# First loads in order of need, the rest held until they land, matmuls on zeros meanwhile, and the constant tables made later

**Profile.** How to read it: one execution, slowest core, us unless ns; L and a number is a source line. 1 busy time by engine, 2 the same in 40 slices (tenths; PEclk the granted TensorE clock), 3 DMA queues, 4 the chain that set the end, 5 groups by cost and what they waited for, 6 DMA issues and landing times.

```text
span 760.5 us, 22041 instructions
## 1 busy us (share of the span) xinstructions
PE 730.6 (96%) x6334; PEld 603.7 (79%) x6335; DVE 371.7 (49%) x1042; ACT 458.0 (60%) x1012; POOL 413.8 (54%) x474
## 2 busy tenths in 40 slices
PE   4999999999989999999999999999999999999996
PEld 3766666666868888888888888888888887778885
DVE  4777777777773333333343333333333433333566
ACT  4788888887535555454545545455555554665675
POOL 2788889888448887144334343343333442333387
PEclk9999999999999999999999999999999999999999
DMA  7788878787559995643344434443344433544763
GB/s 251 216 266 251 279 235 267 243 270 214 154 186 273 263 262 165 102 71 51 57 67 69 60 54 58 69 69 55 58 60 69 69 48 56 60 59 68 201 161 138
DMA packets 135309, 106.97 MB, mean 141 GB/s; under 512 B 71392, under 2 KB 124640, under 8 KB 135264
## 3 DMA queue, kind: packets, MB, share of 16 engines
q1 hardware_dynamic: 121968, 88.63, 44.6%
q0 software_dynamic: 13296, 17.77, 14.4%
HBM read 50.00 MB, written 42.87 MB: 122 GB/s over the span
## 4 chain that ended last, share of the span: by engine, by line
PE 87%; DVE 3%; issue 3%; ACT 2%; POOL 2%; DMA 2%; SPq 0%; DVEq 0%; POOLq 0%; ACTq 0%
PE bank L685 31%; PE bank L704 30%; PE bank L573 7%; PE bank L564 4%; PE bank L735 4%; PE bank L721 4%; PE bank L639 3%; PE bank L628 2%; DMA region<-token_rows_split 1%; DMA rw<-in_rwT 1%; PE bank L599 1%; PE bank L605 1%; POOL region L1349 1%; DVE region L1125 1%; ACT region L824 1%
## 5 line engine op out<-in xcount | busy, mean ns | idle before, releaser
L790 ACT ACTIVATE region<-bank,b 128x256 f32<-128x256 f32 (+1 forms) x448 | 202.7, 453 | 244.3 <-PE bank L685 191.3
L685 PE MATMUL bank<-region,weights 128*128 128x256 bf16 x2256 | 254.5, 273 | 5.6 <-DMA region<-token_rows_split 3.3
L1125 DVE TENSOR_TENSOR region<-region 128x512 bf16<-128x512 f32 (+1 forms) x224 | 145.7, 650 | 227.8 <-ACT region L777 227.2
L704 PE MATMUL bank<-weights,region 128*128 (+1 forms) x2208 | 251.1, 273 | 1.2 <-DVE region L1125 0.9
L685 PEld LDWEIGHTS bank<-region,weights 128*128 (+1 forms) x2256 | 218.5, 98 | 37.0 <-issue 10.5
L704 PEld LDWEIGHTS bank<-weights,region 128*128 128x128 bf16 x2208 | 213.2, 98 | 30.1 <-DVE region L1125 2.7
L1327 POOL DMA_INDIRECT residual_rows<-region,row_slot x71 | 114.0, 1606 | 129.8 <-DVE region L1167 112.4
L777 ACT ACTIVATE region<-region 128x512 bf16<-128x512 f32 (+1 forms) x224 | 131.7, 588 | 5.5 <-PE bank L704 3.7
L1312 POOL TENSOR_SCALAR row_slot<-mark,const 128x1 int32<-128x1 f32 x71 | 26.2, 374 | 126.2 <-DMA residual_rows<-region,row_slot 83.2
L1296 POOL DMA_INDIRECT slot_rows_split<-region,slot_i x64 | 67.9, 1061 | 18.1 <-issue 14.9
L1255 POOL TENSOR_TENSOR weights<-region,weights 128x1152 f32 (+1 forms) x32 | 76.0, 2374 | 0.0
(11 more groups left out here) (139 smaller groups left out, 614.9 us busy)
## 6 DMA issues: line engine op xcount, KB each, us to landing
region<-in_ffn SPq DMA_DIRECT2D x32, 576.0 KB, 4.3
slot_rows_split<-zero SPq DMA_DIRECT2D x31, 286.5 KB, 4.3
region<-token_rows_split SPq DMA_DIRECT2D x16, 512.0 KB, 6.0
region<-residual_rows SPq DMA_DIRECT2D x27, 256.0 KB, 4.8
region<-in_b SPq DMA_DIRECT2D x40, 128.0 KB, 3.3
region<-in_xT SPq DMA_DIRECT2D x16, 256.0 KB, 4.1
region<-in_x SPq DMA_DIRECT2D x32, 128.0 KB, 4.1
token_rows_split<-region SPq DMA_DIRECT2D x32, 128.0 KB, 3.9
```

Source lines behind the costliest of these rows:

```text
L685: mm = pe.matmul(H[f % 4][:, 0:TILE], weights(part * ALL_W + c * FF + f * P, P), XT[p][:, xpart * KC + c, :], start=(m == 0 and c == 0), s ...
L704: mm = pe.matmul(Y[h][:, 0:D], src[:, f, h * P:(h + 1) * P], w2, start=(f == 0 and part == 0 and src is hh), stop=(f == FC - 1 and src is hl))
L790: act.activation(hf[f // 2 % 2][:, f % 2, columns(n)], H[f % 4][:, 0:width], ACT.Gelu_apprx_tanh, bias=bias).then_inc(s_g, 1)
L1125: dve.tensor_tensor(hl[:, 2 * g:2 * g + 2, columns(n)], hf[g % 2][:, :, columns(n)], hh[:, 2 * g:2 * g + 2, columns(n)], ALU.subtract).the ...
```

**Starting point.**

| what | value |
|---|---|
| time, median of 3 runs | 765.62 us (764.88 to 766.04) |
| the profiled execution | 762.37 us, of which the span is 760.5 us |
| PE busy | 730.6 us (96%) |
| ACT, POOL, DVE busy | 458.0, 413.8, 371.7 us |
| PE busy, 0 to 5 us / 5 to 10 us | 0.00 / 1.47 us |
| PE busy, 13.4 to 20 us / 20 to 40 us | 5.37 / 19.84 us |
| DMA, 5 to 10 us / 20 to 40 us | 301 / 242 GB/s |
| granted TensorE clock | 1.00 in each of these stretches |

**Task.**

```python
q, k, v = split(heads(x @ W_qkv.T))              # 16 heads of 16
q = softmax(q) * 16 ** -0.5;  k = exp(k)
k_sum   = exclusive cumsum over buckets of 64 tokens of sum(k)
context = exclusive cumsum over buckets of k.T @ v
attn = (q @ context) / maximum(q @ k_sum, 1e-6)
x = layernorm(x + attn @ W_out.T)
logits = x @ router_w.T + router_b               # 8 experts
w, idx = top_2(softmax(logits)); w = w / sum(w)
y = ffn(x, shared) + sum over the two experts e: w_e * ffn(x, e)   # 256 -> 1024 (gelu) -> 256
out = layernorm(x + y)
```

**Patch.** SyncE loads x first, then the query part of the projection weights, then their key and value part under a semaphore of its own. It holds all other loads until that last one has landed. TensorE multiplies a tile of zeros (`idle`) 22 times before the first projection, and 8 times between the query projection and the key and value projection of step 0. The key and value weights are split in two halves, the key half first. The router's mean, its centred weights, the guard columns, the token numbers and the zero tile are made by VectorE in `constants()` near the end of step 0, and `project(R0_PS, ...)`, the router part of tile 0, moves into step 1. GpSimd waits for `const` and `b2s` in step 3 and not before step 0.

```diff
+        idle = sb("idle", [P, D], HALF)
         region = sb("region", [P, REGION], F32)
...
+        s_idle, s_wkv = sem("s_idle"), sem("s_wkv")
         s_const, s_wq, s_w0, ld_b2s = sem("s_const"), sem("s_wq"), sem("s_w0"), sem("ld_b2s")
...
         def _(sp):
-            sp.dma_start(wqkv_f, wqkv_d).then_inc(s_wq, 16)
             sp.dma_start(xT[0], xT_d[:, :, 0:TILE]).then_inc(ld_xT[0], 16)
+            sp.dma_start(wqkv_f[:, :, 0:D], wqkv_d[:, :, 0:D]).then_inc(s_wq, 16)
+            sp.dma_start(wqkv_f[:, :, D:3 * D], wqkv_d[:, :, D:3 * D]).then_inc(s_wkv, 16)
+            sp.wait_ge(s_wkv, 16)
             sp.dma_start(const[:], const_d).then_inc(s_const, 16)
...
                     if isinstance(t, int) and t == 0:
-                        sp.wait_ge(s_init, 3)
+                        sp.wait_ge(s_init, 4)
                         sp.dma_start(res_d[N_TOK:N_TOK + 2 * P].rearrange("(h p) n -> p h n", p=P),
...
+            def keep_busy(n):
+
+                for _ in range(n):
+                    pe.matmul(X2B[:, D:2 * D], idle[:, 0:P], idle[:], start=True, stop=True)
+
             def router_weights():
+                pe.wait_ge(s_const, 16)
                 pe.wait_ge(s_rw, 16)
...
                 pe.wait_ge(s_wrows, 16)
+                pe.wait_ge(s_rx, 1)
                 for k in range(KC):
...
                     mm.then_inc(s_attnT, 1)
+                if isinstance(t, int) and t == 1:
+                    pe.wait_ge(s_rwc, 1)
+                    project(R0_PS, 0, D, RW).then_inc(s_r0, 1)
                 if live(t, 0):
...
                     if isinstance(t, int) and t == 0:
+                        keep_busy(8)
                         pe.wait_ge(s_init, 2)
-                    project(KV[:, :], k, RW, RW + 2 * D).then_inc(s_kv, 1)
-                    if isinstance(t, int) and t == 0:
-                        pe.wait_ge(s_rwc, 1)
-                        project(R0_PS, k, D, RW).then_inc(s_r0, 1)
+                        project(KV[:, 0:D], k, RW, RW + D)
+                        pe.wait_ge(s_init, 3)
+                        project(KV[:, D:2 * D], k, RW + D, RW + 2 * D).then_inc(s_kv, 1)
+                        router_weights()
+                    else:
+                        project(KV[:, :], k, RW, RW + 2 * D).then_inc(s_kv, 1)
                 if live(t, 1):
...
                     wait(pe, s_attn, t - 1)
+                    if isinstance(t, int) and t == 1:
+                        pe.wait_ge(s_rwc, 1)
                     for r in range(2):
...
-            pe.wait_ge(s_const, 16)
-            router_weights()
+            pe.wait_ge(s_idle, 1)
+            keep_busy(22)
             pe.wait_ge(s_init, 1)
...
                 wait(act, s_kv, t - 1)
+                if isinstance(t, int) and t == 2:
+                    act.wait_ge(s_r0, 1)
                 act.activation(xs[k % 2][:, 0:KC, :], xT[half_of(k)][:, :, (k % 2) * P:(k % 2 + 1) * P], ACT.Copy)\
...
             split_x(0, 0)
-            act.wait_ge(s_wq, 16)
-            act.activation(wqkv[0][:, :, RW:RW + 2 * D], wqkv_f[:, :, D:3 * D], ACT.Copy).then_inc(s_wqh, 1)
+            act.wait_ge(s_wkv, 16)
+            for j in range(2):
+                act.activation(wqkv[0][:, :, RW + j * D:RW + (j + 1) * D], wqkv_f[:, :, (j + 1) * D:(j + 2) * D], ACT.Copy)\
+                    .then_inc(s_wqh, 1)
             steps_A(act, step)
...
                 return ap.rearrange("p (g h) -> p g h", g=KC)
+
+            def constants():
+
+                dve.wait_ge(s_const, 16)
+                for j in range(2):
+                    for g in range(KC):
+                        dve.tensor_scalar(mc[j][:, g, CW:NW], mask[:, P:CW], GUARD, None, ALU.mult)
+                dve.wait_ge(s_mean, 1)
+                dve.tensor_copy(RB_PS, const[:, C_RB:C_RB + EXPERTS])
+                dve.scalar_tensor_tensor(rwc, MEAN_PS.unsqueeze(1).to_broadcast([P, KC, EXPERTS]), -1.0 / D, rw[:],
+                                         ALU.mult, ALU.add).then_inc(s_r, 1)
+                dve.wait_ge(s_r, 2)
+                dve.tensor_copy(wqkv[0][:, :, D:RW], rwc).then_inc(s_r, 1)
+                dve.wait_ge(s_r, 3)
+                dve.tensor_tensor(wqkv[1][:, :, D:RW], rwc, wqkv[0][:, :, D:RW], ALU.subtract).then_inc(s_rwc, 1)
+                for k in range(TOP):
+                    dve.tensor_copy(pair[:, k, :, 0], const[:, C_TOK:C_TOK + TILES])
+                dve.memset(zero[:], 0.0).then_inc(s_init, 1)
...
                     dve.tensor_scalar(ve[(k + 1) % 2], mv[(k + 1) % 2][:, 1:2], EPS, None, ALU.add).then_inc(s_ve, 1)
+                if isinstance(t, int) and t == 1:
+                    dve.wait_ge(s_r0, 1)
+                    dve.tensor_copy(xr[0][:, D:RW], R0_PS).then_inc(s_rx, 1)
                 if live(t, 0):
...
                     context_before(k, 0)
+                if isinstance(t, int) and t == 0:
+                    constants()
                 if live(t, 1):
...
                     dve.bn_aggr(mv[k % 2], stats).then_inc(s_mv, 1)
-                if isinstance(t, int) and t == 0:
-                    dve.wait_ge(s_r0, 1)
-                    dve.tensor_copy(xr[0][:, D:RW], R0_PS).then_inc(s_rx, 1)
                 if isinstance(t, int) and t == 1:
...
+            dve.memset(idle[:], 0.0).then_inc(s_idle, 1)
             for j in range(2):
...
             dve.tensor_tensor(wqkv[1][:, :, 0:D], wqkv_f[:, :, 0:D], wqkv[0][:, :, 0:D], ALU.subtract).then_inc(s_init, 1)
-            dve.wait_ge(s_wqh, 1)
-            dve.tensor_tensor(wqkv[1][:, :, RW:RW + 2 * D], wqkv_f[:, :, D:3 * D], wqkv[0][:, :, RW:RW + 2 * D],
-                              ALU.subtract)\
-                .then_inc(s_init, 1)
-            dve.wait_ge(s_mean, 1)
-            dve.tensor_copy(RB_PS, const[:, C_RB:C_RB + EXPERTS])
-            dve.scalar_tensor_tensor(rwc, MEAN_PS.unsqueeze(1).to_broadcast([P, KC, EXPERTS]), -1.0 / D, rw[:],
-                                     ALU.mult, ALU.add).then_inc(s_r, 1)
-            dve.wait_ge(s_r, 2)
-            dve.tensor_copy(wqkv[0][:, :, D:RW], rwc).then_inc(s_r, 1)
-            dve.wait_ge(s_r, 3)
-            dve.tensor_tensor(wqkv[1][:, :, D:RW], rwc, wqkv[0][:, :, D:RW], ALU.subtract).then_inc(s_rwc, 1)
-            dve.wait_ge(s_const, 16)
             for j in range(2):
-                for g in range(KC):
-                    dve.tensor_scalar(mc[j][:, g, CW:NW], mask[:, P:CW], GUARD, None, ALU.mult)
-            for k in range(TOP):
-                dve.tensor_copy(pair[:, k, :, 0], const[:, C_TOK:C_TOK + TILES])
-            dve.memset(zero[:], 0.0).then_inc(s_init, 1)
+                dve.wait_ge(s_wqh, j + 1)
+                dve.tensor_tensor(wqkv[1][:, :, RW + j * D:RW + (j + 1) * D], wqkv_f[:, :, (j + 1) * D:(j + 2) * D],
+                                  wqkv[0][:, :, RW + j * D:RW + (j + 1) * D], ALU.subtract).then_inc(s_init, 1)
             steps_A(dve, step)
...
             def step(t, k):
+                if isinstance(t, int) and t == 3:
+                    pool.wait_ge(s_const, 16)
+                    pool.wait_ge(ld_b2s, 16)
                 if live(t, 3):
...
             split_x(0, 0)
-            pool.wait_ge(s_const, 16)
-            pool.wait_ge(ld_b2s, 16)
             steps_A(pool, step)
```

**Outcome.** New time over old: 1.0059, so slower.

| | before | after |
|---|---|---|
| time, median of 8 runs each | 765.37 us (763.54 to 766.55) | 769.67 us (767.66 to 771.54) |
| ratio to before, 95% interval | | 1.0059 (1.0042 to 1.0075) |
| the profiled execution, its span | 762.37 us, 760.5 us | 771.54 us, 769.7 us |
| mean granted clock of the profiled execution | 0.998 | 0.988 |

The two profiled executions lie 9.2 us apart, the medians 4.3 us: the profile of before caught an execution quicker than any of its eight timed ones, and the one of after the slowest of its eight. The experiments return to this.

The account below looks back on a forecast made before the run. TensorE was taken to pace the attention stage, so the change acts on the ramp's chain of waits: 3.5 us gained less 1 us lost to ScalarE's waits is 2.5 us; 765.6 - 2.5 = 763.1 us, range 761.3 to 765.2.

Parts of the forecast that it names:

- The projections of step 0 were to end near 8.7 us and those of step 1 to start near 12 us: Start-up ramp: step 0 projections end 4.7 us earlier (13.4 before), step 1 projections start 3.5 us earlier (15.50 before).
- The first chunk was to be issued near 9.5 us and to land 4.5 us after its issue: Expert weight loads: first chunk issued near 9.5 us instead of 5.40, landing 4.5 us later; ScalarE wants it near 11 us.
- Of the gain 1 us was counted as lost to ScalarE's waits: ScalarE's in-order casts, wanting chunks near 11 and 15 us, wait until about 13.5 and 17.5 us; 1 us lost.
- A TensorE without slack was to carry the difference to the end: After the ramp: TensorE, busy 19.84 of 20 us between 20 and 40 us, carries the 2.5 us gain to the end.
- The named way to the other side: Held loads bring both chunks beyond 16 and 20 us, stalling ScalarE and every later step: 767 us; slower outcomes given 0.06.

**Why the prediction was wrong.**

The forecast was 763.1 us (761.3 to 765.2), 2.5 us faster. The kernel took 769.67 us, 4.3 us slower (ratio 1.0059, interval 1.0042 to 1.0075).

**The main cause is the hold.** SyncE kept all other loads back until the key and value weights had landed. With this one wait taken out and all else of the change kept, the kernel took 763.56 us (ratio 0.9989, interval 0.9976 to 1.0002): 6.1 us less by the medians, 5.4 us by the ratios. With the hold kept and only the first two expert weight chunks issued ahead of it, the kernel took 765.24 us (ratio 1.0003, interval 0.9986 to 1.0020): most of the loss came through the lateness of these chunks. The hold acts in three links, each seen in a trace:

1. The DMA engines stood half idle: 165 GB/s between 5 and 10 us, against 294 without the hold. The first expert weight chunk was issued at 10.17 us in place of 5.40 and landed at 16.63. It was no slower on its way, 6.5 us against 6.6 before; it started later.
2. ScalarE works in order. It stood for 5.28 us before the cast of that chunk, and behind the cast lay the small copy that TensorE needed for its numerators (the products of the queries with the context). TensorE idled from 14.56 to 18.14 us, which used up the 3.2 us that it had gained (its projections of step 1 began at 12.28 and not at 15.50 us).
3. After 2.8 us of that idle time the granted clock fell to 1.2 GHz and stayed there until 27.6 us, with TensorE busy from 18.14 on. The twelve projections in that stretch took 3.97 us and not 2.13. The distance to before grew from 0.6 us at the numerators (18.14 against 17.56 us) to 5.1 us at the third cast, and stayed at 5.1 to the last cast (188.02 against 182.87 us).

The Trainium skill, page "TensorE: Matmul & The Clock Gate", section "HAM oscillation — how this bites in real kernels", describes a matmul kernel whose waits for DMA throttle the engine again and again; the trace agrees, with a fall at 17.3 us behind the late chunk and one at 232.4 us behind late token rows.

The mean granted clock of the timed runs fits such a fall in each of them: 0.988 to 0.993 (mean 0.990) for the eight runs after, and 0.995 to 0.998 (mean 0.996) for 27 runs of before that were made beside the variants. The 0.006 between them, times 768 us, is 4.6 us of full-rate work. It does not say where in the kernel the clock was lost.

What the clock alone is worth in the whole time is not shown. With two fills of zeros, 44 more matmuls, the clock did not fall in the start-up and the mean clock of the timed runs was 0.995 to 0.998, close to the 0.996 to 0.997 of before beside them; the fifth cast of a weight chunk came 3.6 us earlier, and still the kernel took 769.50 us (ratio 1.0050, interval 1.0031 to 1.0068).

Step by step:

- The projections of step 0 were to end near 8.7 us and those of step 1 to start near 12 us. The first was 10.0 us, as the key and value weights landed at 7.07 and not 5.8 us. The second held: 12.28 us, 3.2 us earlier than before.
- The first chunk was to be issued near 9.5 us and to land 4.5 us after its issue. This step failed in size. It was issued at 10.17 us and took 6.46 us. The 4.5 us were the median of four chunks; the first of them, issued like this one at the end of the first loads, had taken 6.6 us before the change, and it took 6.3 us without the hold. The addition was off too: 9.5 and 4.5 make 14.0 us, and ScalarE was said to wait until 13.5. For the second chunk, issued at 13.85 us, ScalarE waited 0.80 us.
- Of the gain 1 us was counted as lost to ScalarE's waits. This is the step that turned the sign. Two waits of some 2.5 us each, by the forecast's own times, were priced at 1 us, and no reason was given. Measured were 5.28 us of waiting ScalarE and 3.6 us of idle TensorE, all of the gain, and then a price the sum did not have: the half clock, about 4.5 us at the third cast. Two checks of that price: with the matmuls on zeros left out and the chunk just as late (cast at 16.49 us), slow projections filled the wait, the clock did not fall, and the fifth cast came at 36.25 us instead of 40.31; the whole kernel took 767.06 us (ratio 1.0035, interval 1.0021 to 1.0050). With the idle stretches filled by 44 more matmuls on zeros it came at 36.76 us, also without a fall, though its whole time hardly moved, as said above.
- A TensorE without slack was to carry the difference to the end. It held through the attention stage. Behind it, at 230 us, TensorE waits for token rows for 3.3 to 5.8 us in ten traces (three of before, one of after, six of variants), and in all but one the clock falls there too, in two of three executions of the kernel before as well. So the change is not needed for that fall, and the 9.2 us between the first pair of profiles overstate it: 5.15 us of them stand at the last cast, 1.50 us are the longer wait for token rows and 2.53 us the slower 48 matmuls behind it (7.94 against 5.41 us). From the end of these matmuls on all ten traces take 526.9 to 528.5 us.
- The named way to the other side, chunks "beyond 16 and 20 us" and 767 us, was what came: 16.63 and near 20.5 us. All slower outcomes together were given 6%, and even this one left out the clock.
- The rest of the change is worth less than forecast as well. Without the hold the kernel gained 0.8 us by the ratio, not clear of noise, where 2.5 us were forecast with it; its fifth cast came 2.0 us before that of the first trace of before (33.24 against 35.20 us).

That matmuls on zeros as such bring the clock down is ruled out: without the hold all 30 stayed and the clock was 1.00 from 10 to 40 us. They had a part all the same. They raised the clock early, so that TensorE was done early and then had nothing to do.

What stays open: the kernel with two stretches filled with zeros and the one with a single stretch filled with ones took 769.50 and 768.18 us beside 765.49 us of before, 4.0 and 2.7 us more, though their fifth casts came only 1.6 and 1.2 us late. In the three kernels with a fill TensorE waited 5.68 to 5.80 us for token rows near 230 us, the longest waits of the ten traces, but one trace each does not show whether the fills or chance made them. Also open is why, with one stretch filled by 34 matmuls on zeros, the clock fell at 20.9 us with only 0.7 us idle before it.

**What to carry to other kernels.**

A hold on later loads pays only if nobody wants them soon: before adding one, find the consumer of each held load, above all an in-order engine that has small urgent work queued behind it, and take the landing time from the same load in the trace and not from a median (6.6 against 4.5 us here). A stall of TensorE can cost more than its own length once the clock falls (here 3.6 us of idle time, and some 4.5 us more at the third cast); a sum for a late load needs that second price, or says that it leaves it out. Warming the clock with empty matmuls bought nothing here while the work behind them waited for a load.

**What the runs showed of the hardware.**

- After the fall at 17.3 us TensorE was busy from 18.14 us on and ran at 1.2 GHz for 9.4 us more. With the first two chunks issued ahead of the hold, a fall at 13.4 us was over at 16.8 us. The two stretches at the lower level, 10.2 and 3.4 us, differ by a factor of three.
- An idle stretch of 3.34 us at 224 us in the first trace of before went without a fall; one of 3.74 us in the kernel without matmuls on zeros did not, nor did those of 4.22 and 3.92 us in the other two traces of before.
- In the kernel without matmuls on zeros the granted clock reads 1.00 from the start to 180 us, and yet 18 projections that take 2.28 us with the zeros took 3.98 us at 13.74 us. In the first trace of before it reads 1.00 too while the 18 projections at 9.37 us take 4.14 us. The row of the granted clock did not show the slow start; the durations did.
- A load of 8 KB (the router weights) took 5.86 us in the first trace of before, issued at 2.53 us behind larger loads. Issued near 7.5 us it took 3.1 us in the changed kernel, and 4.67 us with the 1.15 MB of two chunks issued ahead of it. The Trainium skill, page "DMA: Bandwidth & Descriptors", section "Two DMAs through the same engine are not ordered", says that within one queue of a DMA engine descriptors start in order; that agrees with this small load landing later, the more bytes stood ahead of it.
